# Lora's product for the last batch behind its last product of u, the last result in one piece, and blocks of 488, 496, 496, 352 and 352 columns

**Profiler page.** The page is one execution under the profiler, slowest core; times in us unless marked ns, Lnnn a source line. Parts: engine busy times, 40 slices in busy tenths (PEclk is TensorE's granted clock), DMA queues, the critical chain, the costliest instruction groups (busy, mean ns, idle before and its releaser), DMA issues.

```text
span 234.6 us, 2818 instructions; the slowest of 8 cores (230.9 to 234.6 us)
## 1 busy us (share of the span) xinstructions
PE 225.3 (96%) x1129; PEld 198.9 (85%) x1129; DVE 147.3 (63%) x199; ACT 74.7 (32%) x116; POOL 1.2 (0%) x15
## 2 busy tenths in 40 slices
PE   7899999999999999999999999999999999999970
PEld 5787788888888888888888888899999999999960
DVE  1769999936978994699956425685354766710110
ACT  2668478964044330544121202141122140100000
POOL 1000000000000000000000000000000000000000
PEclk9999999999999999999999999999999999999998
DMA  5999999940099832248143243314342342000001
GB/s 133 273 321 311 323 324 327 319 164 0 1 225 291 301 123 87 76 87 316 21 169 105 64 130 113 123 39 129 109 143 64 77 166 94 30 30 30 3 30 32
DMA packets 17013, 33.43 MB, mean 143 GB/s; under 512 B 1504, under 2 KB 13288, under 8 KB 16744
## 3 DMA queue, kind: packets, MB, share of 16 engines
q1 hardware_dynamic: 15128, 30.22, 41.4%
q10 hardware_dynamic: 1872, 3.02, 3.7%
HBM read 29.05 MB, written 4.19 MB: 142 GB/s over the span
## 4 chain that ended last, share of the span: by engine, by line
PE 94%; DMA 2%; ACT 0%; DVE 0%; issue 0%; DVEq 0%
PE ps L721 30%; PE ps L722 30%; PE ps L723 30%; DMA res<-in_w_tiles 2%; PE ps L731 2%; PE ps L756 0%; PE ps L755 0%; ACT w_hi L343 0%; ACT u_hi L343 0%; PE ps L832 0%; PE ps L862 0%; PE ps L865 0%; DVE res L631 0%; PE ps L794 0%; PE ps L795 0%
## 5 line engine op out<-in xcount | busy, mean ns | idle before, releaser
L721 PE MATMUL ps<-w_hi,x_hi 128*128 128x496 f32 (+1 forms) x316 | 114.2, 361 | 0.0
L722 PE MATMUL ps<-w_lo,x_hi 128*128 128x496 f32 (+1 forms) x316 | 114.0, 361 | 0.0
L723 PE MATMUL ps<-w_hi,x_lo 128*128 128x496 f32 (+1 forms) x316 | 113.9, 360 | 0.0
L721 PEld LDWEIGHTS ps<-w_hi,x_hi 128*128 128x128 f32 x316 | 59.4, 188 | 6.9
L722 PEld LDWEIGHTS ps<-w_lo,x_hi 128*128 128x128 f32 x316 | 59.4, 188 | 6.7
L723 PEld LDWEIGHTS ps<-w_hi,x_lo 128*128 128x128 f32 x316 | 59.4, 188 | 6.7
L343 ACT ACTIVATE w_hi<-w_raw 128x992 fp32r<-128x992 f32 (+1 forms) x33 | 30.1, 925 | 60.5 <-DMA w_raw<-in_w_tiles 52.5
L491 DVE TENSOR_TENSOR acc<-acc,w_raw 128x992 f32<-128x992 f32 (+1 forms) x29 | 30.6, 1056 | 20.6 <-DMA w_raw<-in_w_tiles 20.6
L464 DVE TENSOR_TENSOR w_lo<-w_raw,w_hi 128x992 fp32r<-128x992 f32 (+1 forms) x33 | 34.8, 1054 | 1.6 <-ACT w_hi L343 1.6
L631 DVE TENSOR_TENSOR res<-ps,res 128x496 f32<-128x496 f32 (+3 forms) x21 | 11.5, 562 | 27.3 <-PE ps L723 26.8
L464 DVE TENSOR_TENSOR u_lo<-ps,u_hi 128x992 fp32r<-128x992 f32 (+2 forms) x12 | 10.6, 911 | 19.6 <-ACT u_hi L343 19.6
(11 more groups left out here) (100 smaller groups left out, 124.0 us busy)
## 6 DMA issues: line engine op xcount, KB each, us to landing
w_raw<-in_w_tiles SPq DMA_DIRECT2D x19, 496.0 KB, 13.6
w_raw<-in_w_tiles SPq DMA_DIRECT2D x14, 348.0 KB, 3.4
x_raw<-in_x_t SPq DMA_DIRECT2D x5, 512.0 KB, 15.8
res<-in_x_rows SPq DMA_DIRECT2D x2, 992.0 KB, 9.0
out<-res ACTq DMA_DIRECT2D x8, 248.0 KB, 2.3
x_raw<-in_x_t SPq DMA_DIRECT2D x6, 256.0 KB, 7.2
res<-in_x_rows SPq DMA_DIRECT2D x2, 696.0 KB, 5.6
res<-in_w_tiles SPq DMA_DIRECT2D x5, 248.0 KB, 7.2
```

What stands on the lines that cost most here:

```text
L721: mm(dst, a_hi, m_hi, start=start, stop=False)
L722: mm(dst, a_hi, m_lo, start=False, stop=False)
L723: return mm(dst, a_lo, m_hi, start=False, stop=stop)
```

**Old kernel.**

| | before |
|---|---|
| time, median of 3 runs | 236.04 us (235.99 to 236.87) |
| the profiled execution's own time | 236.35 us |
| its span, slowest core (all: 230.9 to 234.6) | 234.6 us |
| granted TensorE clock, die 0 / die 1 | 0.992 / 0.993 |
| TensorE busy | 225.3 us (96%) |
| VectorE busy / ScalarE busy | 147.3 us (63%) / 74.7 us (32%) |
| chain that ended last | TensorE 94%, DMA 2% |
| VectorE's adds of 348 columns to a result in the last block, mean | 522 ns |
| HBM read / written | 29.05 MB / 4.19 MB, 142 GB/s over the span |
| slowest landing of a store of the last two blocks: core 0 / 1 / 4 / 6 | 5.3 / 5.1 / 6.7 / 3.8 us |

**Computes.**

```python
h = gelu(cond @ W0 + b0); h = gelu(h @ W1 + b1)
att = softmax(h @ W2 + b2)                                   # (32, 8)
agg_w = einsum('bk,koi->boi', att, weight); agg_b = att @ bias_k
y = einsum('boi,bih->boh', agg_w, x) + agg_b[:, :, None]     # x: (32, 128, 2048) float32
base_out = einsum('bsd,od->bso', y, W_base) + b_base         # W_base: (2048, 2048)
weights = sparsemax(einsum('bsd,ed->bse', y, W_router) + b_router)   # 8 experts
hr = einsum('bsd,edr->bser', y, lora_A)                      # rank 16
expert_out = einsum('bser,bse,ero->bso', hr, weights, lora_B)
return x + base_out + expert_out
```

**Change tried.** The order of the work at the end, the last store and the widths of the blocks are changed. Lora's three products for batch 3 of the last block stood after chunk 9 of batch 3; they now stand behind the last product of u, ahead of the three products with the mix. The last result, added and stored in two halves before, is added and stored whole. The widths go from 496, 496, 496, 348, 348 to 488, 496, 496, 352, 352.

```diff
--- before.py
+++ after.py
@@ -26,7 +26,7 @@
 
 
 COLS = RT + DOUT
-WIDTH = [496, 496, 496, 348, 348]
+WIDTH = [488, 496, 496, 352, 352]
 BLOCKS = len(WIDTH)
 assert sum(WIDTH) == COLS
 WMAX = max(WIDTH)
@@ -90,7 +90,7 @@
 
 LAST_MIX_AT = {(0, 4): 0, (0, 7): 1, (0, 10): 2, (0, 13): 3}
 LAST_SPREAD = (1, 1)
-OWN_LORA_AT = {(1, 3): 0, (2, 3): 1, (3, 3): 2, (3, 9): 3}
+OWN_LORA_AT = {(1, 3): 0, (2, 3): 1, (3, 3): 2}
 OWN_MIX_AT = {(1, 7): 0, (2, 7): 1, (3, 7): 2}
 
 
@@ -211,10 +211,6 @@
 
             return 2 * n + (b + 1 if n == LAST else b // 2 + 1)
 
-        def pieces(n, b):
-            half = NOUT[n] // 2
-            return [(0, half), (half, NOUT[n])] if (n, b) == (LAST, BATCH - 1) else [(0, NOUT[n])]
-
         def sums_of(i):
 
             return i // PAIRS * PAIRS + max(i % PAIRS, 1)
@@ -319,13 +315,11 @@
 
             for n in (LAST - 1, LAST):
                 for b in range(BATCH):
-                    for i, (c0, c1) in enumerate(pieces(n, b)):
-                        sp.wait_ge(final_done, nth(n, b) + i)
-                        sp.dma_start(out[b, :, BASE[n] + c0:BASE[n] + c1], res[:, n % 2 * BATCH + b, c0:c1])\
-                          .then_inc(stored[n % 2], 16)
+                    sp.wait_ge(final_done, nth(n, b))
+                    sp.dma_start(out[b, :, BASE[n]:BASE[n] + NOUT[n]], res[:, n % 2 * BATCH + b, 0:NOUT[n]])\
+                      .then_inc(stored[n % 2], 16)
             for s in range(2):
-                stores = sum(len(pieces(n, b)) for n in range(s, BLOCKS, 2) for b in range(BATCH))
-                sp.wait_ge(stored[s], stores * 16)
+                sp.wait_ge(stored[s], len(range(s, BLOCKS, 2)) * BATCH * 16)
 
         @block.gpsimd
         def _(pool):
@@ -626,10 +620,9 @@
                 dve.wait_ge(out_done, nth(n, b))
                 dve.wait_ge(agg_added, nth(n, b))
                 bank_set = (n + 1) % 2 if n == LAST else n % 2
-                for c0, c1 in pieces(n, b):
-                    rows = res[:, n % 2 * BATCH + b, c0:c1]
-                    nc.vector.tensor_tensor(out=rows, in0=ps[:, bank_set, b, LEAD[n] + c0:LEAD[n] + c1], in1=rows, op=ALU.add)\
-                      .then_inc(final_done, 1)
+                rows = res[:, n % 2 * BATCH + b, 0:NOUT[n]]
+                nc.vector.tensor_tensor(out=rows, in0=ps[:, bank_set, b, LEAD[n]:WIDTH[n]], in1=rows, op=ALU.add)\
+                  .then_inc(final_done, 1)
 
             nc.vector.memset(ones_r[:, :].bitcast(F32), 1.0).then_inc(ones_set, 1)
             nc.vector.memset(u_hi[:, 0, :].bitcast(F32), 1.0).then_inc(ones_set, 1)
@@ -858,6 +851,8 @@
                         mix_product(LAST, OWN_MIX_AT[b, c], slice(0, WIDTH[LAST]), other, False, True).then_inc(out_done, 1)
 
             b, w = BATCH - 1, WIDTH[LAST]
+            pe.wait_ge(final_done, nth(LAST - 1, b))
+            lora_product(LAST, b, other, True, False)
             pe.wait_ge(u_hi_done, nth_u(LAST, b))
             mm(ps[:, other, b, 0:w], mix_hi[:, b, :], u_hi[:, b, 0:w], start=False, stop=False)
             mm(ps[:, other, b, 0:w], mix_lo[:, b, :], u_hi[:, b, 0:w], start=False, stop=False)
```

**Effect.** Faster: a run takes 1.6% less time than it did.

| | before | after |
|---|---|---|
| time, median of 4 runs on the same chip | 236.25 us (235.99 to 236.87) | 232.76 us (232.56 to 233.09) |
| ratio, 95% interval | | 0.9837 [0.9803, 0.9871] |
| span, slowest core (all cores) | 234.6 us (230.9 to 234.6) | 230.9 us (228.7 to 230.9) |
| start of the first product with u_hi of the last batch, mean of 8 cores | 226.11 us | 225.64 us |
| from there to the end of the span, mean of 8 cores (lowest to highest) | 7.09 us (5.9 to 8.9) | 4.34 us (4.1 to 5.0) |

The kernel is 1.6% faster. By the means of the eight cores, 0.47 us of it (226.11 less 225.64) was won before the first product with u_hi, and 2.75 us (7.09 less 4.34) behind it. I call the stretch from that product to the end of the span the tail.

The account below looks back on a forecast made before the run. TensorE was taken to bound the kernel almost to the end, with 94% of the chain that ended last. Terms 0.45 + 0.15 + 0.2 = 0.8 us off 236.04 gave 235.2 us, range 234.2 to 236.3 us.

Parts of the forecast that it names:

- Lora's three products fill the wait of 0.55 us and save about 0.45 us: Before the last batch's first product with u_hi: moved products fill TensorE's idle 0.55 us; the tail starts about 0.45 us earlier.
- One add and one issue are 0.15 us quicker than two: Last result: one add of 352 columns takes some 0.52 us, its store issued right behind, about 0.15 us earlier.
- The widths cost nothing in sum: All blocks: block 0 loses 8 columns, the last two win 4 each; the sum of columns stays, so nothing is counted.
- One store saves 0.2 us of the landing: Landing of the last result: one whole store may save some of the slowest landing, 5.3 us; put at 0.2 us.
- lands like those before it: Faster side: a last store landing like earlier whole ones, mostly 2.7 us, suffices for the 1.2 us gain; faster 0.36.
- The way to the slower side: Kernel's end: a later-landing single store and wider last blocks together make some 1.3 us more, 237.3 us; slower 0.04.

**Why the prediction was wrong: the landing of the last store was worth 2.6 us, not 0.2.**

The change puts three products of Lora's behind the last product of u, adds and stores the last result whole, and makes the blocks 488, 496, 496, 352 and 352 columns wide. It took the kernel from 236.25 to 232.76 us, ratio 0.9837 [0.9803, 0.9871]. Forecast were 235.2 us and a range of 234.2 to 236.3; the time lies below it, and the stated chance of a gain over 0.5% was 0.36.

**The main cause.** The last two stores of the kernel before met 8 bytes behind a multiple of 64, at byte 7496 of each row of `out`, in rows that themselves started 16 bytes behind such a multiple. Nearly all of their packets were sent as early as with the cut moved (on core 4 a few came up to 0.8 us later), but on core 4 the span went on for 5 us after the last one; after the change it goes on for 1 us. Moving the meeting point alone by 8 bytes onto a multiple (cut at column 172 instead of 174, old widths, two stores still) shortened the stretch from the first product with u_hi to the end from 7.09 to 4.67 us and the kernel, on one chip, from 244.20 to 241.75 us (ratio 0.9907 [0.987, 0.9944]). The new widths alone, where all starts and ends are multiples of 64, gave 4.20 us and a ratio of 0.9875 [0.9818, 0.9931], two stores still. One whole store alone, with the old widths, gave 4.78 us. The change does both, and takes 4.34 us. What is shown is that the place of the cut is the cause; what happens in memory there is not.

**Point by point.**

- *Lora's three products fill the wait of 0.55 us and save about 0.45 us.* Right. With that move alone, 0.49 us went from the last block on a core at an undisturbed clock (37.96 to 37.47 us), and between the kernels before and after the first product with u_hi starts 0.47 us earlier in the mean of the cores.
- *One add and one issue are 0.15 us quicker than two.* Right in kind: from the first product with u_hi to the issue of the last store it is 1.58 us after. Before, core 4 has 1.8 us (225.61 to 227.4).
- *The widths cost nothing in sum.* Right for the products of TensorE, and only for them. From one first copy of u_hi to the next, block 3 (348 to 352 columns) grew from 36.20 to 36.57 us on core 4:

```profile
150.94 1.90 ACT L343 ACTIVATE u_hi<-ps 128x992 fp32r<-128x992 f32 x2 [0.73 <-PE ps L723]
187.14 1.40 ACT L343 ACTIVATE u_hi<-ps 128x696 fp32r<-128x696 f32 x2 [3.47 <-PE ps L723]
```

```profile
149.56 1.89 ACT L337 ACTIVATE u_hi<-ps 128x992 fp32r<-128x992 f32 x2 [1.22 <-PE ps L716]
186.13 1.41 ACT L337 ACTIVATE u_hi<-ps 128x704 fp32r<-128x704 f32 x2 [3.66 <-PE ps L716]
```

  The last block grew by 0.44 us with the new widths alone (37.96 to 38.40 us), and block 0 ended 0.8 us earlier in the mean of the cores (52.70 to 51.94 us), though these ends lie up to 2 us apart from core to core. (The 0.43 ns for a column is the difference of the two widths; 0.67 and 0.48 us divided by their columns give 0.45 and 0.46.) But the widths were counted as nothing with an eye to TensorE's columns only. That the same numbers times 4 bytes are the addresses of every store was not seen, and there lay a gain of 1.3% (ratio 0.9875 with the new widths alone).
- *One store saves 0.2 us of the landing.* This step failed. It was mis-sized: the slowest landing went from 4.94 to 2.38 us in the mean of the cores, 2.6 us. One whole store with the old widths already brought it to 3.26 us; the new widths alone, with two stores, to 2.34. The row that showed it was at hand: nine stores of one line, median 2.7 us and slowest 5.3 on core 0, slowest 6.7 us on core 4, and the slow ones were the smallest, 87 KB, when the DMA engines had nothing else to do. Core 4 of before, whole stores and halves, KB and median us to landing:

```profile
out<-res SPq DMA_DIRECT2D x7, 174.0 KB, 3.3
out<-res SPq DMA_DIRECT2D x2, 87.0 KB, 6.2
```

  By size and load alone one would expect them to be the quickest. The prediction even named "lands like those before it" as the way to be faster, and then weighed it as a chance, not as an excess of 2 to 3 us that wanted a cause.
- *The way to the slower side, one store of 176 KB that lands later than two of 87 KB.* It fell: with the widths of after, whole or in halves it is nearly the same (4.34 and 4.20 us to the end). The 6.7 us that the prediction puts on the slowest core there are those of core 4; core 0, the slowest, has 5.3.

With 2.6 us in place of 0.2 the sum is 0.45 + 0.15 + 2.6 = 3.2 us; the means of the cores give 3.22 us, the measured times 3.49 us. The slowest core sets the time, and the long tails differed from core to core (5.9 to 8.9 us before, 4.1 to 5.0 after), so the slowest one won a little more than the mean.

**The write into memory.** The page "Collectives: The Full Stack" of the Trainium skill, section "Rules for kernel authors", gives 32-byte alignment of buffers as what prevents a read-modify-write in hardware. The runs agree in so far as the slowest landing was 2.34 us in the mean of the cores where all stores begin and end on multiples, and up to 6.7 us on a core where two met off them, and rows on a multiple of 32 that is none of 64 landed as fast as rows on a multiple of 64 (median 2.3 us for both, twelve stores of ScalarE on core 4). Whether the memory reads and writes again, no run here shows. The page "DMA: Bandwidth & Descriptors" of the Trainium skill, section "Anatomy of one DMA — SWDGE (gpsimd) path", says for that path that most of the fixed cost is the receipt of the write from the target memory. The stores here are issued by SyncE, not on that path, and the trace fits it all the same: on core 4 most of the time that was saved lies behind the last packet (5 us to the end of the span before, 1 us after).

**What stays open.** Why an off start of the rows and an off meeting point together cost 1.3 us more than the sum of each by itself, a size that rests on single executions, not all on one chip. Whether two stores must be in flight together for the cost, or each is slow for its own edge; whether the length of the rows (696 and 712 bytes, no multiples of 16) has a part; and whether a meeting point on a multiple of 32 that is none of 64 would do.

**What to carry to other kernels.**

When an output is cut by columns, work out the byte at which each piece starts and ends in memory, and put every cut on a multiple of 64, which was fast in every run here; above all where two stores in flight together meet, as the meeting point 8 bytes behind such a multiple was the costly one. Look at the slowest landing of the stores beside their median, on every core, and at the empty time behind the last packet: a small store on idle DMA engines that lands later than large ones is worth a question, and here its cause could be taken away. And a wait of TensorE at the end can be filled with products of an accumulation that don't depend on what it waits for, as they may come in any order.

**What the runs showed of the hardware.**

- A cut moved by two columns of float32 (8 bytes) changed the tail by 2.4 us with the old widths (and the time on one chip by 2.45 us) and by 1.1 us with the new ones, without any change in the bytes stored.
- Not only the last store gained. All whole stores by SyncE have an edge at byte 6800 with the old widths, 16 bytes behind a multiple of 32. Their median landing, in the mean of the cores, was 2.81 us before and 2.09 us with the new widths alone; on one and the same chip it was 2.53 us with the old widths (cut at 172) and 2.05 us with the new ones (cut at 178). In the middle of the kernel nothing waited for it: block 3 took longer only by its columns (36.20 and 36.57 us).
- The kernel after has 2.20 us there, as its cores 0 and 1 landed their stores in 2.7 us, although all of them lie on multiples of 64 (the other six: 2.0 to 2.1). Why, no run shows; a core can be slower by as much as an off start costs.
- ScalarE's twelve stores, on multiples of 32 with the old widths and of 64 with the new ones, landed in a median of 2.3 us in both (core 4 of the two kernels on one chip).
- Two stores of 88 KB side by side, on multiples, came to an end as early as one of 176 KB: 4.20 and 4.34 us from the first product with u_hi.
